# More frequent warm-up matmuls, and a row transposition moved one step later, in an attention stage on one core

### What is the reference?

```python
scale = HD ** (-0.5)                       # HD = 4
qkv = x @ w_qkv.T
q = q.reshape(B, N, H, 2, HD)              # B, N, H = 2, 1024, 16
k = k.reshape(B, N, H, 2, HD)
v = v.reshape(B, N, H, 2 * HD)
def sdpa(qi, ki):
    s = jnp.einsum('bnhd,bmhd->bhnm', qi, ki) * scale
    p = jax.nn.softmax(s, axis=-1)
    return jnp.einsum('bhnm,bmhe->bhne', p, v)
a1 = sdpa(q[:, :, :, 0], k[:, :, :, 0])
a2 = sdpa(q[:, :, :, 1], k[:, :, :, 1])
o = a1 - lam * a2
```

### Which lines change?

The bursts of warm-up products come every 22 slots in place of every 86, so 31 times in place of 8 (`EXPS` is 683). The transposition of a turn `t` moves from the end of TensorE's step `t - 1` to the middle of its step `t`, behind the wait for the exponential `t - 2` that step has anyway and directly ahead of the wait for the row copy. ScalarE's copy moves from ahead of exponential `t - 1` to ahead of exponential `t`.

```diff
-        WARM_SLOTS = range(8, EXPS, 86)
+        WARM_SLOTS = range(8, EXPS, 22)
...
                 end = first + size
-                if e + 1 in turn_at:
-                    row_copy(turn_at[e + 1])
+                if e in turn_at:
+                    row_copy(turn_at[e])
                 act.wait_ge(scoresT_ready, end)
...
                 if e in WARM_SLOTS:
                     warm()
                 if e in turn_at:
+                    turn_row(turn_at[e])
                     pe.wait_ge(row_held, turn_at[e] + 1)
                 scores(e)
-                if e + 1 in turn_at:
-                    pe.wait_ge(exp_ready, e)
-                    turn_row(turn_at[e + 1])
                 if e in part_at:
                     weigh(part_at[e])
```

### What did one profiled run look like?

How to read it: one execution, slowest core, us unless ns; L and a number is a source line. 1 busy time by engine, 2 the same in 40 slices (tenths; PEclk the granted TensorE clock), 3 DMA queues, 4 the chain that set the end, 5 groups by cost and what they waited for, 6 DMA issues and landing times. The chain is left out here.

```text
span 3248.1 us, 71437 instructions
## 1 busy us (share of the span) xinstructions
PE 2811.0 (87%) x27236; PEld 1698.4 (52%) x27244; DVE 2460.6 (76%) x3103; ACT 2115.1 (65%) x3079; POOL 1310.8 (40%) x923
## 2 busy tenths in 40 slices
PE   5899999996588888888888888888888888779997
PEld 3122222224355555555555555555555555568886
DVE  3899999981388888787887878787888888556664
ACT  2488888883177777777877777777787878511111
POOL 2000000000377666666575657565756666300000
PEclk8799999997699999999999999999999999989998
DMA  3111111100100001000100010001000000000001
GB/s 129 27 30 28 28 28 28 28 19 6 36 30 7 7 14 35 7 7 15 35 7 7 15 35 7 7 15 35 7 7 14 14 7 7 4 27 0 0 0 33
DMA packets 56462, 64.30 MB, mean 20 GB/s; under 512 B 24742, under 2 KB 38964, under 8 KB 55348
## 3 DMA queue, kind: packets, MB, share of 16 engines
q1 hardware_dynamic: 55380, 60.58, 6.9%
q10 hardware_dynamic: 864, 0.79, 0.1%
HBM read 36.69 MB, written 7.34 MB: 14 GB/s over the span
## 5 line engine op out<-in xcount | busy, mean ns | idle before, releaser
L886 DVE TENSOR_REDUCE a_minus_max<-a_ps_max 128x1 f32<-128x1024 f32 x512 | 597.0, 1219 | 56.6 <-PE a_ps_max L811 49.6
L794 ACT ACTIVATE a_expT<-a_ps_scoresT 128x512 f32<-128x512 f32 (+1 forms) x683 | 529.9, 809 | 83.9 <-PE a_ps_scoresT L829 75.0
L1178 POOL TENSOR_TENSOR b_turned_q<-b_rot_q,b_turned_q 128x1024 f32<-128x1024 f32 x96 | 227.6, 2370 | 374.4 <-DVE b_turned_q L1541 374.4
L844 PE MATMUL a_ps_out<-a_expT,v_aug 128*32 128x256 f32 x4096 | 327.9, 392 | 5.4 <-ACT a_outT L781 4.8
L1449 PE MATMUL b_psD<-b_w_qkv,b_xs 128*128 (+1 forms) x384 | 214.2, 646 | 128.4 <-ACT b_outT L1289 128.4
L1276 ACT ACTIVATE b_kT<-b_psD 64x512 f32<-64x512 f32 x384 | 227.4, 592 | 130.9 <-PE b_psD L1366 123.9
L1610 DVE STREAM_TRANSPOSE b_probsT<-b_probs 32x512 f32<-32x512 f32 x384 | 265.6, 692 | 9.0
L765 POOL CAST a_max_hi<-a_minus_max 128x16 bf16<-128x16 f32 x32 | 6.3, 198 | 629.4 <-DVE a_minus_max L886 629.4
L1218 POOL TENSOR_TENSOR b_probs<-b_probs,b_inv_sum 128x1024 f32<-128x1024 f32 x96 | 182.8, 1904 | 183.7 <-DVE b_inv_sum L1586 183.7
L1405 PE MATMUL b_psS<-b_kT,b_qT 128*32 128x128 f32 x6144 | 207.5, 276 | 55.9 <-ACT b_kT L1276 55.4
L829 PE MATMUL a_ps_scoresT<-a_q_op,a_k_op 26*128 26x512 bf16 x1024 | 243.5, 386 | 11.3 <-ACT a_expT L794 4.4
(11 more groups left out here) (296 smaller groups left out, 5891.9 us busy)
## 6 DMA issues: line engine op xcount, KB each, us to landing
b_v_edge<-b_v SPq DMA_DIRECT2D x96, 128.0 KB
b_w_qkv<-L_ffn_Wqkv SPq DMA_DIRECT2D x6, 1536.0 KB
a_q_op<-terms_q SPq DMA_DIRECT2D x128, 48.0 KB
a_k_op<-terms_k SPq DMA_DIRECT2D x128, 48.0 KB
joined<-a_outT SPq DMA_DIRECT2D x256, 16.0 KB
b_w_o<-L_ffn_Wo SPq DMA_DIRECT2D x6, 512.0 KB
a_q_op<-a_max_rows SPq DMA_DIRECT2D x128, 4.0 KB
b_w<-L_ffn_W SPq DMA_DIRECT2D x6, 341.0 KB
```

The lines of the kernel that those rows point to most:

```text
L794: act.activation(expT[:, to:to + 512 * size], ps_scoresT[:, at:at + 512 * size], ACT.Exp, scale=SCALE_A).then_inc(exp_ready, 1)
L844: last_mm = pe.matmul(ps_out[lo:lo + 32, 256 * part:256 * part + 256], v_aug[:, b * T8 + kt, head, :], expT[:, at:at + 256], start=(kt == ...
L886: dve.tensor_reduce(minus_max[p % 2][:, side, 0, qt:qt + 1], ps_max[u % 2][:], AX.X, ALU.max, negate=True).then_inc(max_taken, 1)
L1178: pool.tensor_tensor(turned[:], rot[:], turned[:], ALU.add).then_inc(added, 1)
```

### What were the times without the change?

| what | value |
|---|---|
| median of 3 runs | 3262.19 us |
| lowest and highest run | 3249.88 and 3265.43 us |
| the profiled execution | 3249.88 us, span in the trace 3248.1 us |
| TensorE busy over the span | 2811.0 us, 87% |
| VectorE busy | 2460.6 us, 76% |
| ScalarE busy | 2115.1 us, 65% |
| GpSimd busy | 1310.8 us, 40% |
| first and last transposed scores (L829) | 109.4 and 751.7 us |
| warm-up products (L851) | 64 weight loads, from 119.9 to 687.6 us |

### Did it help?

Run time went up by 2.9%.

The kernel after the change took 3351.8 us (median of 4 runs, 3343.33 to 3379.68), the kernel before beside it 3263.81 us (4 runs, 3249.88 to 3276.34). The ratio is 1.029, 95% interval 1.021 to 1.036: slower by 88 us, twice the 43 us forecast. The profiled execution took 3336.01 us, its span is 3334.0 us, 85.9 us more than before.

What follows compares the result with a forecast made beforehand. TensorE together with VectorE was taken to set the pace between 160 and 720 us. The sum was 3262.2 + 42 for the bursts + 1 for the moved transposition = 3305 us, range 3288 to 3321.

Steps and rivals of the forecast that it cites:

- The granted clock is already 1.00, so there is none to win: Attention stage, 160 to 720 us: clock at 2.4 GHz, so more warm-up products win no clock; no term in the sum.
- The moved transposition changes little, -5 to +8 us, taken as +1: At the 31 turns: exponential first hides ScalarE's 0.58 us wait, but TensorE waits for the row copy; +1 us.
- A burst costs 1.82 us, 23 more cost 42: Attention stage: each added warm-up burst lengthens it by 1.82 us, from GpSimd's marks per three pairs; +42 us over 23.
- The way to the other side: Turns and join: 18 us of row waits won, at most 21 from the join's clock; 3265 us; faster: chance 0.02.

### Why was the prediction wrong?

The direction was right, the size was half: +43 us was forecast, 3305 us with at most 3321, and the kernel took 3351.8 us, +88. The main cause of what was missed is a clock that the change loses at times: TensorE falls from 2.4 to 1.2 GHz behind a stall of 0.86 us that the moved transposition makes at every third turn (a turn is where the maxima of the next pair of maps are transposed). Of the 88 us about 42 are the added bursts, 15 the turns' own length and 31 the falls.

**The granted clock is already 1.00, so there is none to win: true, but read from one side only.** That a clock stands at its top says nothing of how much it takes to lose it. After the change the profiled execution has five falls to 1.2 GHz within the attention stage, four of them before the last pair of maps, and the pairs in which three of those lie take 28.14, 28.24 and 29.66 us in place of 22.4. With nothing changed but three more products of 512 columns in each turn, ahead of the transposition, these four are gone (one of 3.4 us is left, behind the last maximum scores) and the kernel takes 3318.08 us, 34 us less, though it does more. This term was not in the sum at all: it was put at nothing because the clock had nothing to win.

**The moved transposition changes little, -5 to +8 us, taken as +1: the failed step, together with the clock left at its top.** The weighing saw that ScalarE's exponential no longer waits for the transposed row, and that the copy then stands ahead of the next scores. It put no size to that wait. TensorE is idle 0.36 us, from the end of the transposition over the copy to the scores, at 20 of the 31 turns; at the other 11 the copy also stands behind the exponential of 1.02 us ahead of it in ScalarE's order, and TensorE is idle 0.86 us (1.08 at the last):

```profile
256.33 0.28 PE L817 MATMUL a_ps_scoresT<-ident,a_minus_max 128*32 128x128 f32 x1
...
257.17 0.25 ACT L774 ACTIVATE a_max_rows<-a_ps_scoresT 32x128 bf16<-32x128 f32 x1
...
257.47 0.39 PE L828 MATMUL a_ps_scoresT<-a_q_op,a_k_op 26*128 26x512 bf16 x1 [0.86 <-ACT a_max_rows L774]
```

That is the timeline of the kernel after at a turn with the long gap and no fall. All gaps together are 16.9 us of idle TensorE. What the turns cost by themselves, after what ScalarE wins, shows where no fall is near: three pairs of maps take 65.53 us in place of 58.67, of which three bursts are 5.46, so 0.47 us a turn and 31 x 0.47 = 15 us, already beyond the upper bound of 8. Its larger cost comes through the clock: with the moved transposition alone, and the bursts as rare as before, the kernel took 3411.6 us, +155 (its runs +116 to +190), with the clock at 1.2 GHz for half of the stage; the same kernel with three products ahead of each transposition took 3276.78 us, +20. So the part that was forecast at +1 us is by itself the worst one.

**A burst costs 1.82 us, 23 more cost 42: right.** The added bursts alone gave 3291.12 us, +35 by the runs, and a stage 43 us longer in the trace, with the clock at 1.00 up to the last pair of maps. What was not seen is their other side. Once the transposition is moved, they shorten the falls: with bursts 22 slots apart a fall lasted 3 to 21 us, with bursts 86 slots apart 31 to 126 us. Together the two parts cost +88 us, less than the +35 and +155 that they cost apart: next to the moved transposition the added bursts win 155 - 88 = 67 us.

**The way to the other side did not come.** The wait for the transposed row did leave ScalarE, but the wait of exponentials for scores grew by more. The waits of the kernel before, 100 to 830 us, and of the kernel after, 100 to 860 us (us in total, times, longest us):

```profile
ACT a_expT L794 <- PE a_ps_scoresT L829: 75.0, 163, 7.4
```

```profile
ACT a_expT L793 <- PE a_ps_scoresT L828: 169.6, 237, 7.4
...
DVE a_minus_max L883 <- PE a_ps_max L810: 113.4, 95, 4.7
...
ACT a_max_rows L774 <- PE a_ps_scoresT L817: 31.9, 1, 31.9
```

The row copy waits once, for the first row, where it had waited 32 times and 50.1 us; the exponentials wait 169.6 us for their scores, where they had waited 75.0. With the bursts alone they wait 118.0, so 43 of the 95 us more come with the bursts; the rest comes with the turns and the falls. And the join behind the stage got no better clock from the later last burst: 0.58 in the 100 us after the stage, against 0.62 before. The case for a faster kernel had a slip besides: 3265 less 15 is 3250 us, not 3245.

**The account, in us:** 42 for the bursts, 15 for the turns' own stall, and the rest, 88 - 42 - 15 = 31, for the falls. The last term is by subtraction. The kernel with three products in each turn bears it out in size but doesn't measure it cleanly: it is 34 us faster (26, each against the kernel before that ran beside it), and that is the falls less what the products cost. In the profiled execution, with 83.1 in the stage, the rest is 26; the four longer pairs of maps give 5.7 + 5.8 + 7.2 + 1.7 = 20 of it. The fifth fall lies in the last pair, where no pair's length shows it, and gets the remainder by subtraction; that it belongs to the turn is less sure, as the kernel with the bursts alone also has a fall in its last pair, of 3.4 us and without a gap at a turn. The number and the length of the falls change from run to run: the fastest run had a mean clock of 0.947 over the whole kernel and took 3336.01 us, the slowest 0.932 and 3379.68 us.

Not settled: why some of the long gaps are followed by no fall. In the kernel after five of eleven have one, with the moved transposition alone six of ten at the full clock; at 257 and at 519 us stand two gaps of 0.86 us in one trace, the first without and the second with a fall. None of the short gaps of 0.36 us has one.

### What carries over to other kernels?

Where an engine can lose its clock behind an idle gap, a stall of under a microsecond has two prices, its own length and the clock it may cost; ask of every new wait of TensorE whether the stage's clock is safe. When a producer's step is moved next to its consumer, read the order of the engine between them: here the copy of 0.25 us stood behind an exponential of 1.02 us. And a measure against a lost clock is judged with the stall it answers: the bursts alone are a loss of 35 us, beside the moved transposition a gain of 67 us, and the moved transposition with three products at each turn and no added bursts did better than either, though at +20 us it is still slower than no change.

### What did the runs show of the hardware?

- TensorE's clock fell from 2.4 to 1.2 GHz 1.4 to 2.2 us after the end of an idle gap of only 0.86 us (1.08 in one of five cases), in a stage that otherwise ran at 1.00. With the moved transposition alone the six falls came between 0.3 us before and 2.6 us after the end of such a gap. In the two traces 11 of 21 gaps of 0.86 or 1.08 us at the full clock had a fall, and none of 34 gaps of 0.36 us.
- It did not come back by being busy with the stage's own small matmuls: busy 79.10 of 80 us, at a granted clock of 0.50 throughout. A burst of 8 products on all 128 rows and columns brought it back each time it met the clock low, by 1.2 us after its end at the latest. With three such products ahead of each transposition (0.82 us in the timeline, the idle gap then 0.36 us, 0.43 at the last turn) it fell at none of the 31 turns, in both kernels that had them.
- At 1.2 GHz the stage ran at 0.63 of its pace at 2.4 GHz, 58 against 92 ScalarE instructions in 80 us, while one of them took 0.75 us on average at the low clock and 0.74 at the high one.
